# Splitting the 768 columns of a layer's first weight matrix into 512 and 256 in place of 384 and 384

## The chip, the core and the metric

The kernel runs on one core of one Trainium2 chip. The metric is the time of one execution on the device in microseconds (us). The engines that matter here are PE (matrix products, with its own stream of weight loads), DVE and ACT (elementwise work); SP issues the loads from memory. They run side by side, each through its own list of instructions in order, and wait for each other by semaphores. PE writes its results to PSUM, which has 8 banks of 128 partitions by 512 fp32 columns.

## What is computed

A small graph network over 128 nodes of 768 features and 2,048 edges: a first block with layer norm, three message-passing layers and attention of 8 heads, then a graph attention block. The part that matters here is the loop over the three layers:

```python
nodes = node_features @ Wn.T + bn
for l in range(L):                                  # L = 3
    msgs = nodes[src] + nodes[dst] + edge_proj
    agg = jax.ops.segment_sum(msgs, dst, num_segments=n)
    combined = jnp.concatenate([nodes, agg], axis=-1)   # 128 x 1536
    h = combined @ W1[l].T + b1[l]                      # 128 x 768
    h = _layernorm(h, ln_g[l], ln_b[l])
    h = jax.nn.relu(h)
    h = h @ W2[l].T + b2[l]
    nodes = h + nodes
```

## The kernel before

All weights of the first block stream through a ring of 8 slots in SBUF; SP loads one slot (1,152 KB, a "group") at a time, when its last content has been split. A group holds two jobs. A job is 3 blocks of 128 rows of a weight matrix by 384 columns (`JU` = 3, `HF` = 384). To keep fp32 accuracy with fast matmuls, each weight job is split in two parts: ACT casts it to `w_hi` in the rounded type fp32r (`high`, line 775), DVE subtracts and stores the rest as `w_lo` (`low`, line 1018). The activations are split likewise (`nodesT_hi`, `nodesT_lo`, `aggT_hi`, `aggT_lo`). PE then makes nine matmuls for a job (`products`): three of hi x `w_hi` (line 360), three of hi x `w_lo` (line 363), three of lo x `w_hi` (line 369), and reports the job in `job_used`. There are four buffers of split weights (`JSLOTS` = 4), so the cast of job j waits until job j - 4 has been used.

A layer has 12 jobs. The first eight (here k0 to k7) are `combined @ W1.T`, 12 blocks of 128 rows by two halves of columns: half 0 accumulates in bank 0, half 1 in bank 1. k0 and k1 take the first half of the nodes' rows for bank 0 and bank 1, k2 and k3 the second half; then k4 and k5 are the two parts of the aggregate for bank 0, k6 and k7 those for bank 1. Behind k0 PE turns the second half of the nodes and makes the aggregate products (line 505).

```python
for half in range(2):
    bank = banks[half]
    agg_job(bank, l, j0 + 4 + 2 * half, 0)
    agg_job(bank, l, j0 + 5 + 2 * half, 1)
```

Then comes the hand-over to layer norm. DVE takes statistics of bank 0 when k5 is used and of bank 1 when k7 is used (`stats_half`, line 976), combines them (line 979), ACT takes the root (line 731), DVE the reciprocal (line 983) and then the normalised values `xhat` in three pieces of 128, 256 and 384 columns (`normalise`, line 986). PE turns each piece (line 392), ACT applies scale, shift and relu (line 741) and the last four jobs of the layer, the product with W2, begin in `first_chunks` (lines 428 to 435). While the statistics run, PE does the biases of the next product (line 350), adds the nodes through an identity product (line 547) and four warming matmuls (`keep_warm`, line 380).

The order on each engine is written by hand. DVE's order in a layer is: splits of k2, nodes' low part, two sums of the aggregate, split of k3, low part of the aggregate's first half (line 1015), split of k4, low part of the second half, splits of k5, k6, k7 and of the first W2 job, then the statistics.

Of the kernel before, what the change touches and what calls it, by code (L numbers as in the profile page):

```python
# [63 lines left out]
def build(nc, x, idx, ef, wstream, we, wo, biases, small_in, out):  # L64
    ctx = ExitStack()
    with ctx:
# [3 lines left out]
        def sem(name):  # L70
# [4 lines left out]

        ring = sb("ring", [128, SLOTS, GU, HF])
        we_sb = sb("we_sb", [128, DE // 128, D])
# [3 lines left out]
        assert wo_slot + wo_slots <= SLOTS  # L81
        wo_sb = ring[:].rearrange("p s u f -> p (s u f)")[
            :, wo_slot * GU * HF:wo_slot * GU * HF + C * D].rearrange("p (c f) -> p c f", c=C)
# [31 lines left out]
        w_lo = sb("w_lo", [128, JSLOTS, JU, HF], F32R)  # L115
        x_sb = sb("x_sb", [128, D])
# [222 lines left out]
        def _(pe):  # L339
            bias_seen = []  # L340

            def bias(bank, name, at, start=False):
# [7 lines left out]
                pe.matmul(bank[:, 0:HF], pick[:, p // 32, :], brow[:, c + at:c + at + HF],  # L350
                          start=start, stop=False)

            def products_hi(bank, j, his, his_ready=None, before=0, start=False):

                js = j % JSLOTS
                pe.wait_ge(hi_ready, j + 1)
                for i in range(JU):
                    if his_ready is not None:
                        pe.wait_ge(his_ready, before + i + 1)
                    pe.matmul(bank[:, 0:HF], his[i], w_hi[:, js, i, :], start=start and i == 0, stop=False)  # L360
                pe.wait_ge(lo_ready, j + 1)
                for i in range(JU):
                    pe.matmul(bank[:, 0:HF], his[i], w_lo[:, js, i, :], start=False, stop=False)  # L363

            def products_lo(bank, j, los, act_lo, stop=False):

                pe.wait_ge(*act_lo)
                for i in range(JU):
                    mm = pe.matmul(bank[:, 0:HF], los[i], w_hi[:, j % JSLOTS, i, :],  # L369
                                   start=False, stop=stop and i == JU - 1)  # L370
# [50 lines left out]
            def first_chunks(ver, j0):  # L421

                js, ks = j0 % JSLOTS, (j0 + 1) % JSLOTS
                pe.wait_ge(hi_ready, j0 + 2)
                pe.wait_ge(lo_ready, j0 + 1)
                for i in range(HC):
                    pe.wait_ge(hT_hi_ready, C * ver + i + 1)
                    pe.matmul(banks[2][:, 0:HF], hT_hi[:, i, :], w_hi[:, js, i, :], start=False, stop=False)
                    pe.matmul(banks[2][:, 0:HF], hT_hi[:, i, :], w_lo[:, js, i, :], start=False, stop=False)
                    pe.matmul(banks[3][:, 0:HF], hT_hi[:, i, :], w_hi[:, ks, i, :], start=False, stop=False)  # L430
                    if i == 0:
                        xhat_turn(ver, (2,))
                pe.wait_ge(lo_ready, j0 + 2)
                for i in range(HC):
                    pe.matmul(banks[3][:, 0:HF], hT_hi[:, i, :], w_lo[:, ks, i, :], start=False, stop=False)

# [288 lines left out]
        def _(act):  # L725
# [49 lines left out]
            def high(j):  # L775

                g, part = j // 2, j % 2
# [67 lines left out]
            def wo_high(k):  # L845
                act.wait_ge(in_wo, 16)
                act.wait_ge(job_used, JOBS + k - JSLOTS + 1)
                nc.scalar.copy(w_hi[:, (JOBS + k) % JSLOTS, :, :], wo_chunk(k)).then_inc(hi_ready, 1)

# [94 lines left out]
        def _(dve):  # L944
# [73 lines left out]
            def low(j):  # L1018

                g, part = j // 2, j % 2  # L1020
                dve.wait_ge(hi_ready, j + 1)
                V.tensor_tensor(w_lo[:, j % JSLOTS, :, :], ring[:, g % SLOTS, part * JU:(part + 1) * JU, :],  # L1022
                                w_hi[:, j % JSLOTS, :, :].bitcast(F32), ALU.subtract).then_inc(lo_ready, 1)

# [43 lines left out]
            for l in range(L):  # L1068
# [16 lines left out]
                normalise(1 + l, [banks[0][:, 0:HF], banks[1][:, 0:HF]])  # L1085
                low(j0 + 9)
# [216 lines left out]
```

## Time and profile before

| | |
|---|---|
| median of 3 runs | 155.58 us (155.18 to 156.13) |
| the profiled execution | 155.35 us |
| its span, first to last instruction | 153.3 us |
| PE busy | 145.4 us, 971 matmuls |
| PE weight loads busy | 135.5 us |
| DVE busy | 129.5 us, 223 instructions |
| ACT busy | 112.1 us, 210 instructions |
| read from memory | 36.52 MB |

The times of the profile count from the first instruction of one profiled execution; what lies outside its span (2 us) is start and end. A matmul's record goes from the start of its stream to the arrival of its last result, so records of matmuls that follow each other overlap; the distance of their starts is what one costs.

### The profile page before, as it was taken

Reading aid. Unit: us, or ns where it says so; the run is one execution under the profiler, and the core shown is the slowest. Engines: PE = TensorE matmul, PEld = TensorE weight load, DVE = VectorE, ACT = ScalarE, POOL = GpSimd, SP = SyncE. Lnnn points to the kernel's source line nnn. Section 1 sums busy time; section 2 is a strip of 40 time slices with the busy share of each in tenths; the row PEclk is TensorE's granted clock in tenths of the full one; section 3 lists DMA queues with packets and bytes.
Section 4 is the critical chain, followed back from the end, with each engine's and each line's share of the span. In section 5 each row is a group of like instructions: output and inputs, shape, how many; then the busy total and the mean of one; then the engine's idle time right before and its main releaser. Section 6 shows DMA issues by size and latency. Waiting matters only on the chain.

```text
span 153.3 us, 2637 instructions
## 1 busy us (share of the span) xinstructions
PE 145.4 (95%) x971; PEld 135.5 (88%) x971; DVE 129.5 (84%) x223; ACT 112.1 (73%) x210; POOL 3.8 (2%) x16
## 2 busy tenths in 40 slices
PE   6999999999999999999999999999999999989980
PEld 6988999999869999959999987999999999969870
DVE  6986886999879699978889988969795997877584
ACT  3059705996597799869599759689679597638972
POOL 6000300000000000000000000000000000000000
PEclk9999999999999999999999999999999999999999
DMA  4999699999999999996777893096000000000002
GB/s 123 394 420 395 201 425 433 430 418 423 423 423 421 415 423 426 423 421 189 277 260 289 329 418 154 0 322 295 4 0 2 0 0 0 4 0 0 0 0 103
DMA packets 5857, 37.12 MB, mean 242 GB/s; under 512 B 1044, under 2 KB 1622, under 8 KB 2390
## 3 DMA queue, kind: packets, MB, share of 16 engines
q1 hardware_dynamic: 5625, 36.77, 60.4%
q10 hardware_dynamic: 221, 0.20, 0.4%
q8 instruction: 7, 0.11, 0.3%
q14 instruction: 4, 0.03, 0.1%
HBM read 36.52 MB, written 0.39 MB: 241 GB/s over the span
## 4 chain that ended last, share of the span: by engine, by line
PE 76%; DVE 13%; ACT 7%; issue 2%; ACTq 0%; DVEq 0%
PE bank L369 19%; PE bank L360 17%; PE bank L363 17%; PE bank L505 3%; DVE xhat L986 3%; PE bank L392 2%; ACT shared L912 2%; DVE stats L976 2%; DVE shared L964 2%; ACT shared L903 2%; PE bank L350 2%; PE bank L595 2%; PE bank L398 2%; DVE shared L995 2%; ACT ring L922 2%
## 5 line engine op out<-in xcount | busy, mean ns | idle before, releaser
L1022 DVE TENSOR_TENSOR w_lo<-ring,w_hi 128x1152 fp32r<-128x1152 f32 x52 | 68.9, 1353 | 4.1 <-ACT w_hi L781 3.8
L781 ACT CAST w_hi<-ring 128x1152 fp32r<-128x1152 f32 x52 | 59.0, 1162 | 8.3 <-DMA ring<-wstream 4.6
L369 PE MATMUL bank<-w_hi,aggT_lo 128*128 128x384 f32 x90 | 20.7, 344 | 0.0
L360 PE MATMUL bank<-w_hi,nodesT_hi 128*128 128x384 f32 x78 | 19.6, 358 | 0.1
L363 PE MATMUL bank<-w_lo,nodesT_hi 128*128 128x384 f32 x78 | 17.8, 335 | 0.0
L369 PE MATMUL bank<-w_hi,nodesT_lo 128*128 128x384 f32 x78 | 17.8, 335 | 0.0
L360 PE MATMUL bank<-w_hi,aggT_hi 128*128 128x384 f32 x72 | 16.9, 342 | 0.0
L363 PE MATMUL bank<-w_lo,aggT_hi 128*128 128x384 f32 x72 | 16.4, 336 | 0.0
L369 PEld LDWEIGHTS bank<-w_hi,aggT_lo 128*128 128x128 f32 x90 | 15.5, 188 | 0.4
L360 PEld LDWEIGHTS bank<-w_hi,nodesT_hi 128*128 128x128 f32 x78 | 13.3, 189 | 0.8 <-ACT nodesT_hi L843 0.4
L363 PEld LDWEIGHTS bank<-w_lo,nodesT_hi 128*128 128x128 f32 x78 | 13.8, 188 | 0.2
L369 PEld LDWEIGHTS bank<-w_hi,nodesT_lo 128*128 128x128 f32 x78 | 13.9, 188 | 0.0
L360 PEld LDWEIGHTS bank<-w_hi,aggT_hi 128*128 128x128 f32 x72 | 12.5, 188 | 0.4
L363 PEld LDWEIGHTS bank<-w_lo,aggT_hi 128*128 128x128 f32 x72 | 12.7, 188 | 0.1
L731 ACT ACTIVATE std<-mv,eps 128x1 f32<-128x1 f32 x5 | 1.5, 294 | 13.4 <-DVE mv L979 13.4
L380 PEld LDWEIGHTS bank<-ones 128*128 128x128 bf16 x82 | 7.1, 127 | 2.5 <-POOL ones L318 1.3
L380 PE MATMUL bank<-ones 128*128 128x128 bf16 x82 | 7.8, 272 | 1.3 <-POOL ones L318 1.3
L409 PE MATMUL bank<-shared 128*128 128x128 f32 x64 | 7.9, 279 | 0.0
L409 PEld LDWEIGHTS bank<-shared 128*128 128x128 f32 x64 | 7.6, 195 | 0.0
L392 PE MATMUL bank<-ident,xhat 128*128 128x128 f32 x30 | 5.9, 291 | 1.3 <-DVE xhat L986 0.7
L1001 DVE TENSOR_TENSOR nodesT_lo<-bank,nodesT_hi 128x384 fp32r<-128x384 f32 x8 | 4.4, 555 | 2.7 <-ACT nodesT_hi L759 2.7
L759 ACT CAST nodesT_hi<-bank 128x384 fp32r<-128x384 f32 x8 | 3.9, 483 | 3.8 <-PE bank L398 3.8
(145 smaller groups left out, 227.9 us busy)
## 6 DMA issues: line engine op xcount, KB each, us to landing
ring<-wstream SPq DMA_DIRECT2D x26, 1152.0 KB, 10.2
ring<-wo SPq DMA_DIRECT2D x1, 2304.0 KB, 8.5
shared<-ef SPq DMA_DIRECT2D x4, 512.0 KB, 6.2
we_sb<-we SPq DMA_DIRECT2D x1, 768.0 KB, 4.6
x_sb<-x SPq DMA_DIRECT2D x1, 384.0 KB, 4.7
out<-ring SPq DMA_DIRECT2D x3, 128.0 KB, 1.7
small<-small_in ACTq DMA_DIRECT2D x1, 161.0 KB, 4.0
brow<-bias_p SPq DMA_DIRECT2D x6, 6.0 KB
```

Of the source, the lines that this page charges most:

```text
L360: pe.matmul(bank[:, 0:HF], his[i], w_hi[:, js, i, :], start=start and i == 0, stop=False)
L363: pe.matmul(bank[:, 0:HF], his[i], w_lo[:, js, i, :], start=False, stop=False)
L369: mm = pe.matmul(bank[:, 0:HF], los[i], w_hi[:, j % JSLOTS, i, :], start=False, stop=stop and i == JU - 1)
L380: pe.matmul(banks[bank][:, 0:128], ones[:], ones[:], start=True, stop=True)
L392: mm = pe.transpose(turned(n, c)[1], xhat[:, c * 128:(c + 1) * 128], ident[:])
L409: mm = pe.matmul(banks[k][:, 0:128], ef_sb[:, j, k * 128:(k + 1) * 128], oh_dst[:, j, :], start=j == 0, stop=j == ET - 1)
L505: mm = pe.matmul(banks[6 + half][:, c % HC * 128:(c % HC + 1) * 128], nodes[:, c * 128:(c + 1) * 128], mixT[:], start=True, stop=True)
L759: nc.scalar.copy(nodesT_hi[:, half * HC:(half + 1) * HC, :], bank3(4 + half, HC)).then_inc(nodesT_hi_ready, 1)
L781: nc.scalar.copy(w_hi[:, j % JSLOTS, :, :], ring[:, g % SLOTS, part * JU:(part + 1) * JU, :]).then_inc(hi_ready, 1)
L986: V.tensor_scalar(xhat[:, a * 128:b * 128], halves[half][:, at:at + (b - a) * 128], mv[:, 0:1], rstd[:, 0:1], ALU.subtract, ALU.mult).then ...
L1001: V.tensor_tensor(nodesT_lo[:, cs, :], bank3(4 + half, HC), nodesT_hi[:, cs, :].bitcast(F32), ALU.subtract).then_inc(nodesT_lo_ready, 1)
L1022: V.tensor_tensor(w_lo[:, j % JSLOTS, :, :], ring[:, g % SLOTS, part * JU:(part + 1) * JU, :], w_hi[:, j % JSLOTS, :, :].bitcast(F32), ALU ...
```

## The change

W1's columns are cut at 512 in place of 384. The jobs k0, k2, k4, k6 have 512 columns and accumulate in bank 0, the jobs k1, k3, k5, k7 have 256 and accumulate in bank 1. The four aggregate jobs now alternate between the banks too: k4 and k5 are the first part for bank 0 and bank 1, k6 and k7 the second part. Casts and subtractions of these jobs work on 1,536 and 768 elements a partition in place of 1,152; a group of the ring holds one job of 512 and one of 256 columns, in the same number of bytes. The buffers of split weights are now four tensors, two of them 512 columns wide. The statistics of bank 0 cover 512 columns and wait for k6, those of bank 1 cover 256 and wait for k7. The third piece of `xhat`, columns 384 to 768, lies in both banks and is written by two instructions. All other jobs (Wn, W2, Wqkv, Wo) keep 384 columns.

```diff
+FIRST = (512, 256)
...
-        w_hi = sb("w_hi", [128, JSLOTS, JU, HF], F32R)
+        w_hi = [sb(f"w_hi{i}", [128, JU * wide], F32R) for i, wide in enumerate((FIRST[0], HF, FIRST[0], HF))]
...
+        def width(j):
+
+            in_layer = (j - J_N) % J_L
+            return FIRST[in_layer % 2] if J_N <= j < J_N + L * J_L and in_layer < J_1 else HF
...
             def products_hi(bank, j, his, his_ready=None, before=0, start=False):
 
-                js = j % JSLOTS
+                out = bank[:, 0:width(j)]
                 pe.wait_ge(hi_ready, j + 1)
                 for i in range(JU):
                     if his_ready is not None:
                         pe.wait_ge(his_ready, before + i + 1)
-                    pe.matmul(bank[:, 0:HF], his[i], w_hi[:, js, i, :], start=start and i == 0, stop=False)
+                    pe.matmul(out, his[i], high_part(j)[:, i, :], start=start and i == 0, stop=False)
...
-                bias(h0, "1", l * D, start=True)
-                bias(h1, "1", l * D + HF, start=True)
+                bias(h0, "1", l * D, start=True, wide=FIRST[0])
+                bias(h1, "1", l * D + FIRST[0], start=True, wide=FIRST[1])
...
-                for half in range(2):
-                    bank = banks[half]
-                    agg_job(bank, l, j0 + 4 + 2 * half, 0)
-                    agg_job(bank, l, j0 + 5 + 2 * half, 1)
+                for part in range(2):
+                    agg_job(h0, l, j0 + 4 + 2 * part, part)
+                    agg_job(h1, l, j0 + 5 + 2 * part, part)
...
-                nc.scalar.copy(w_hi[:, j % JSLOTS, :, :],
-                               ring[:, g % SLOTS, part * JU:(part + 1) * JU, :]).then_inc(hi_ready, 1)
+                nc.scalar.copy(high_part(j), loaded(j)).then_inc(hi_ready, 1)
...
-            def normalise(n, halves):
+            def normalise(n, halves, cut=HF):
+
                 dve.wait_ge(std_ready, n + 1)
                 link(V.reciprocal(rstd[:], std[:]))
                 for a, b, _ in PIECES[n]:
-                    half, at = a // HC, a % HC * 128
-                    V.tensor_scalar(xhat[:, a * 128:b * 128], halves[half][:, at:at + (b - a) * 128],
-                                    mv[:, 0:1], rstd[:, 0:1], ALU.subtract, ALU.mult).then_inc(xhat_ready, 1)
+                    for src, first, last in ((halves[0], 0, cut), (halves[1], cut, D)):
+                        at, end = max(a * 128, first), min(b * 128, last)
+                        if at < end:
+                            ins = V.tensor_scalar(xhat[:, at:end], src[:, at - first:end - first],
+                                                  mv[:, 0:1], rstd[:, 0:1], ALU.subtract, ALU.mult)
+                    ins.then_inc(xhat_ready, 1)
...
-                dve.wait_ge(job_used, j0 + J_1 - 2)
-                link(stats_half(0, banks[0][:, 0:HF]))
+                h0, h1 = banks[0][:, 0:FIRST[0]], banks[1][:, 0:FIRST[1]]
+                dve.wait_ge(job_used, j0 + J_1 - 1)
+                link(stats_half(0, h0))
                 dve.wait_ge(job_used, j0 + J_1)
-                link(stats_half(1, banks[1][:, 0:HF]))
+                link(stats_half(1, h1))
```

PE's list before, the four aggregate jobs k4 to k7 of a layer (three rows a job, x3 is three matmuls):

```order
L360 MATMUL bank<-w_hi,aggT_hi 128x384 x3
L363 MATMUL bank<-w_lo,aggT_hi 128x384 x3
L369 MATMUL bank<-w_hi,aggT_lo 128x384 x3
L360 MATMUL bank<-w_hi,aggT_hi 128x384 x3
L363 MATMUL bank<-w_lo,aggT_hi 128x384 x3
L369 MATMUL bank<-w_hi,aggT_lo 128x384 x3
L360 MATMUL bank<-w_hi,aggT_hi 128x384 x3
L363 MATMUL bank<-w_lo,aggT_hi 128x384 x3
L369 MATMUL bank<-w_hi,aggT_lo 128x384 x3
L360 MATMUL bank<-w_hi,aggT_hi 128x384 x3
L363 MATMUL bank<-w_lo,aggT_hi 128x384 x3
L369 MATMUL bank<-w_hi,aggT_lo 128x384 x3
```

The same place after the change, where line 380 stands for 360, 383 for 363 and 389 for 369:

```order
L380 MATMUL bank<-w_hi,aggT_hi 128x512 x3
L383 MATMUL bank<-w_lo,aggT_hi 128x512 x3
L389 MATMUL bank<-w_hi,aggT_lo 128x512 x3
L380 MATMUL bank<-w_hi,aggT_hi 128x256 x3
L383 MATMUL bank<-w_lo,aggT_hi 128x256 x3
L389 MATMUL bank<-w_hi,aggT_lo 128x256 x3
L380 MATMUL bank<-w_hi,aggT_hi 128x512 x3
L383 MATMUL bank<-w_lo,aggT_hi 128x512 x3
L389 MATMUL bank<-w_hi,aggT_lo 128x512 x3
L380 MATMUL bank<-w_hi,aggT_hi 128x256 x3
L383 MATMUL bank<-w_lo,aggT_hi 128x256 x3
L389 MATMUL bank<-w_hi,aggT_lo 128x256 x3
```

The count of matmuls stays and the widths alternate; k5 and k6 have changed places between the banks.

DVE's list before, from the split of k4 to the first split behind the hand-over (the four splits in one row are k5, k6, k7 and the first W2 job):

```order
L1022 TENSOR_TENSOR w_lo<-ring,w_hi 128x1152
L1015 TENSOR_TENSOR aggT_lo<-xhat,aggT_hi 128x384
L1022 TENSOR_TENSOR w_lo<-ring,w_hi 128x1152
L1015 TENSOR_TENSOR aggT_lo<-xhat,aggT_hi 128x384
L1022 TENSOR_TENSOR w_lo<-ring,w_hi 128x1152 x4
L976 BN_STATS stats<-bank 128x6 x2
L979 BN_AGGR mv<-stats 128x2
L983 RECIPROCAL rstd<-std 128x1
L986 TENSOR_SCALAR xhat<-bank,mv,rstd 128x128
L986 TENSOR_SCALAR xhat<-bank,mv,rstd 128x256
L986 TENSOR_SCALAR xhat<-bank,mv,rstd 128x384
L1022 TENSOR_TENSOR w_lo<-ring,w_hi 128x1152
```

The same place after the change, beginning with the split of k5, with line 1042 for 1022, 993 for 976 and 1006 for 986:

```order
L1042 TENSOR_TENSOR w_lo<-ring,w_hi 128x768
L1042 TENSOR_TENSOR w_lo<-ring,w_hi 128x1536
L1042 TENSOR_TENSOR w_lo<-ring,w_hi 128x768
L1042 TENSOR_TENSOR w_lo<-ring,w_hi 128x1152
L993 BN_STATS stats<-bank 128x6 x2
L996 BN_AGGR mv<-stats 128x2
L1001 RECIPROCAL rstd<-std 128x1
L1006 TENSOR_SCALAR xhat<-bank,mv,rstd 128x128
L1006 TENSOR_SCALAR xhat<-bank,mv,rstd 128x256
L1006 TENSOR_SCALAR xhat<-bank,mv,rstd 128x128
L1006 TENSOR_SCALAR xhat<-bank,mv,rstd 128x256
L1042 TENSOR_TENSOR w_lo<-ring,w_hi 128x1152
```

The splits now go 768, 1536, 768 and 1152 elements, and `xhat` has a fourth instruction; nothing has changed its place.

## Rows read from the trace of the kernel before

**Rows 1.** The profile's page: busy time of the engines, PE's clock, the chain by engine.

```profile
PE 145.4 (95%) x971; PEld 135.5 (88%) x971; DVE 129.5 (84%) x223; ACT 112.1 (73%) x210; POOL 3.8 (2%) x16
...
PEclk9999999999999999999999999999999999999999
...
PE 76%; DVE 13%; ACT 7%; issue 2%; ACTq 0%; DVEq 0%
```

**Rows 2.** The chain of waits around layer 1's hand-over: start us, us, what, how many.

```profile
66.02 0.58 DVE stats L976
...
68.31 0.44 PE bank L392 x2
```

**Rows 3.** PE in order of time, layer 1: start us, us, engine, line, operation, tiles, shapes, count.

```profile
60.01 0.68 PE L363 MATMUL bank<-w_lo,aggT_hi 128*128 128x384 f32 x3
...
61.57 0.70 PE L363 MATMUL bank<-w_lo,aggT_hi 128*128 128x384 f32 x3
...
62.63 0.68 PE L360 MATMUL bank<-w_hi,aggT_hi 128*128 128x384 f32 x3
...
64.19 0.68 PE L360 MATMUL bank<-w_hi,aggT_hi 128*128 128x384 f32 x3
...
66.09 1.45 PE L547 MATMUL bank<-nodes,ident 128*128 128x384 f32 x4
67.38 0.39 PE L380 MATMUL bank<-ones 128*128 128x128 bf16 x4
67.86 0.33 PE L392 MATMUL bank<-ident,xhat 128*128 128x128 f32 x1
```

**Rows 4.** DVE in order of time, same stretch; in brackets idle time before, and what ended it.

```profile
51.41 0.56 DVE L1001 TENSOR_TENSOR nodesT_lo<-bank,nodesT_hi 128x384 fp32r<-128x384 f32 x1 [0.66 <-ACT nodesT_hi L759]
...
57.84 0.55 DVE L1015 TENSOR_TENSOR aggT_lo<-xhat,aggT_hi 128x384 fp32r<-128x384 f32 x1
58.31 1.35 DVE L1022 TENSOR_TENSOR w_lo<-ring,w_hi 128x1152 fp32r<-128x1152 f32 x1
...
60.04 5.16 DVE L1022 TENSOR_TENSOR w_lo<-ring,w_hi 128x1152 fp32r<-128x1152 f32 x4
65.12 0.56 DVE L976 BATCH_NORM_STATS2 stats<-bank 128x6 f32<-128x384 f32 x1
66.02 0.57 DVE L976 BATCH_NORM_STATS2 stats<-bank 128x6 f32<-128x384 f32 x1 [0.34 <-PE bank L369]
...
67.39 1.45 DVE L986 TENSOR_SCALAR xhat<-bank,mv,rstd 128x128 f32<-128x128 f32 x3
```

**Rows 5.** All engines in order of time, 68.7 to 69.5 us.

```profile
68.79 0.19 PEld L428 LDWEIGHTS bank<-w_hi,aggT_hi 128*128 128x128 f32 x1 [0.28 <-issue]
68.83 0.41 PE L428 MATMUL bank<-w_hi,aggT_hi 128*128 128x384 f32 x1
...
69.08 0.33 PE L429 MATMUL bank<-w_lo,aggT_hi 128*128 128x384 f32 x1
...
69.42 0.27 PE L392 MATMUL bank<-ident,xhat 128*128 128x128 f32 x1
```

**Rows 6.** ACT in order of time, layer 1 and the hand-over behind it.

```profile
54.13 2.23 ACT L781 CAST w_hi<-ring 128x1152 fp32r<-128x1152 f32 x2
56.24 0.96 ACT L765 CAST aggT_hi<-xhat 128x384 fp32r<-128x384 f32 x2
...
66.86 0.29 ACT L731 ACTIVATE std<-mv,eps 128x1 f32<-128x1 f32 x1 [1.26 <-DVE mv L979]
67.06 1.14 ACT L781 CAST w_hi<-ring 128x1152 fp32r<-128x1152 f32 x1
```

**Rows 7.** DVE and PE in order of time, layer 2, k4.

```profile
83.07 1.35 DVE L1022 TENSOR_TENSOR w_lo<-ring,w_hi 128x1152 fp32r<-128x1152 f32 x1
...
84.77 0.68 PE L363 MATMUL bank<-w_lo,aggT_hi 128*128 128x384 f32 x3
```

**Rows 8.** Groups of instructions by shape: busy us, mean ns; the aggregate product.

```profile
L505 PE MATMUL bank<-mixT,nodes 128*128 128x128 f32 x36 | 4.5, 275 | 0.0
```

More of the change, by code:

```diff
@@ L73, in build @@
         banks = [ctx.enter_context(nc.psum_tensor(f"bank{i}", [128, 512], F32)) for i in range(8)]
-        ring = sb("ring", [128, SLOTS, GU, HF])
+        ring = sb("ring", [128, SLOTS, GU * HF])
         we_sb = sb("we_sb", [128, DE // 128, D])
@@ L81, in build @@
         assert wo_slot + wo_slots <= SLOTS
-        wo_sb = ring[:].rearrange("p s u f -> p (s u f)")[
+        wo_sb = ring[:].rearrange("p s f -> p (s f)")[
             :, wo_slot * GU * HF:wo_slot * GU * HF + C * D].rearrange("p (c f) -> p c f", c=C)
@@ L112, in late @@
             return flat if len(shape) == 2 else flat.rearrange("p (a b) -> p a b", a=shape[1])
-        w_hi = sb("w_hi", [128, JSLOTS, JU, HF], F32R)
-        w_lo = sb("w_lo", [128, JSLOTS, JU, HF], F32R)
+        w_hi = [sb(f"w_hi{i}", [128, JU * wide], F32R) for i, wide in enumerate((FIRST[0], HF, FIRST[0], HF))]
+        w_lo = [sb(f"w_lo{i}", [128, JU * wide], F32R) for i, wide in enumerate((FIRST[0], HF, FIRST[0], HF))]
         x_sb = sb("x_sb", [128, D])
@@ L246, in bank3, with in_columns, high_part, low_part @@
             return banks[b][:, 0:n * 128].rearrange("p (c n) -> p c n", c=n)
+        def width(j):
+            in_layer = (j - J_N) % J_L
+            return FIRST[in_layer % 2] if J_N <= j < J_N + L * J_L and in_layer < J_1 else HF
+        def in_columns(flat, j):
+            return flat[:, 0:JU * width(j)].rearrange("p (u f) -> p u f", u=JU)
+        def high_part(j):
+            return in_columns(w_hi[j % JSLOTS], j)
+        def low_part(j):
+            return in_columns(w_lo[j % JSLOTS], j)
+        def loaded(j):
+            g, at = j // 2, j % 2 * JU * width(j - 1)
+            return in_columns(ring[:, g % SLOTS, at:], j)
         def nodes_done(ver, half):
@@ L340, in _, with bias @@
             bias_seen = []
-            def bias(bank, name, at, start=False):
+            def bias(bank, name, at, start=False, wide=HF):
                 p, c = BIAS[name]
@@ L349, in bias @@
                         pe.wait_ge(in_brow[i], 48)
-                pe.matmul(bank[:, 0:HF], pick[:, p // 32, :], brow[:, c + at:c + at + HF],
+                pe.matmul(bank[:, 0:wide], pick[:, p // 32, :], brow[:, c + at:c + at + wide],
                           start=start, stop=False)
             def products_hi(bank, j, his, his_ready=None, before=0, start=False):
-                js = j % JSLOTS
+                out = bank[:, 0:width(j)]
                 pe.wait_ge(hi_ready, j + 1)
@@ L359, in products_hi @@
                         pe.wait_ge(his_ready, before + i + 1)
-                    pe.matmul(bank[:, 0:HF], his[i], w_hi[:, js, i, :], start=start and i == 0, stop=False)
+                    pe.matmul(out, his[i], high_part(j)[:, i, :], start=start and i == 0, stop=False)
                 pe.wait_ge(lo_ready, j + 1)
                 for i in range(JU):
-                    pe.matmul(bank[:, 0:HF], his[i], w_lo[:, js, i, :], start=False, stop=False)
+                    pe.matmul(out, his[i], low_part(j)[:, i, :], start=False, stop=False)
             def products_lo(bank, j, los, act_lo, stop=False):
@@ L368, in products_lo @@
                 for i in range(JU):
-                    mm = pe.matmul(bank[:, 0:HF], los[i], w_hi[:, j % JSLOTS, i, :],
+                    mm = pe.matmul(bank[:, 0:width(j)], los[i], high_part(j)[:, i, :],
                                    start=False, stop=stop and i == JU - 1)
@@ L421, in first_chunks @@
             def first_chunks(ver, j0):
-                js, ks = j0 % JSLOTS, (j0 + 1) % JSLOTS
                 pe.wait_ge(hi_ready, j0 + 2)
@@ L427, in first_chunks @@
                     pe.wait_ge(hT_hi_ready, C * ver + i + 1)
-                    pe.matmul(banks[2][:, 0:HF], hT_hi[:, i, :], w_hi[:, js, i, :], start=False, stop=False)
-                    pe.matmul(banks[2][:, 0:HF], hT_hi[:, i, :], w_lo[:, js, i, :], start=False, stop=False)
-                    pe.matmul(banks[3][:, 0:HF], hT_hi[:, i, :], w_hi[:, ks, i, :], start=False, stop=False)
+                    pe.matmul(banks[2][:, 0:HF], hT_hi[:, i, :], high_part(j0)[:, i, :], start=False, stop=False)
+                    pe.matmul(banks[2][:, 0:HF], hT_hi[:, i, :], low_part(j0)[:, i, :], start=False, stop=False)
+                    pe.matmul(banks[3][:, 0:HF], hT_hi[:, i, :], high_part(j0 + 1)[:, i, :], start=False, stop=False)
                     if i == 0:
@@ L434, in first_chunks @@
                 for i in range(HC):
-                    pe.matmul(banks[3][:, 0:HF], hT_hi[:, i, :], w_lo[:, ks, i, :], start=False, stop=False)
+                    pe.matmul(banks[3][:, 0:HF], hT_hi[:, i, :], low_part(j0 + 1)[:, i, :], start=False, stop=False)
             def nodes_product(ver, j0):
@@ L775, in high @@
             def high(j):
-                g, part = j // 2, j % 2
+                g = j // 2
                 act.wait_ge(in_slot[g % SLOTS], 16 * (g // SLOTS + 1))
@@ L847, in wo_high @@
                 act.wait_ge(job_used, JOBS + k - JSLOTS + 1)
-                nc.scalar.copy(w_hi[:, (JOBS + k) % JSLOTS, :, :], wo_chunk(k)).then_inc(hi_ready, 1)
+                nc.scalar.copy(high_part(JOBS + k), wo_chunk(k)).then_inc(hi_ready, 1)
             def v_out(g):
@@ L1018, in low @@
             def low(j):
-                g, part = j // 2, j % 2
                 dve.wait_ge(hi_ready, j + 1)
-                V.tensor_tensor(w_lo[:, j % JSLOTS, :, :], ring[:, g % SLOTS, part * JU:(part + 1) * JU, :],
-                                w_hi[:, j % JSLOTS, :, :].bitcast(F32), ALU.subtract).then_inc(lo_ready, 1)
+                V.tensor_tensor(low_part(j), loaded(j), high_part(j).bitcast(F32), ALU.subtract).then_inc(lo_ready, 1)
             def hT_low(n, part):
@@ L1079, in _ @@
                     low(j0 + j)
-                dve.wait_ge(job_used, j0 + J_1 - 2)
-                link(stats_half(0, banks[0][:, 0:HF]))
+                h0, h1 = banks[0][:, 0:FIRST[0]], banks[1][:, 0:FIRST[1]]
+                dve.wait_ge(job_used, j0 + J_1 - 1)
+                link(stats_half(0, h0))
                 dve.wait_ge(job_used, j0 + J_1)
-                link(stats_half(1, banks[1][:, 0:HF]))
+                link(stats_half(1, h1))
                 aggregate_stats()
-                normalise(1 + l, [banks[0][:, 0:HF], banks[1][:, 0:HF]])
+                normalise(1 + l, [h0, h1], FIRST[0])
                 low(j0 + 9)
@@ L1123, in wo_low @@
             def wo_low(k):
-                js = (JOBS + k) % JSLOTS
                 dve.wait_ge(hi_ready, JOBS + k + 1)
-                V.tensor_tensor(w_lo[:, js, :, :], wo_chunk(k), w_hi[:, js, :, :].bitcast(F32),
+                V.tensor_tensor(low_part(JOBS + k), wo_chunk(k), high_part(JOBS + k).bitcast(F32),
                                 ALU.subtract).then_inc(lo_ready, 1)
@@ L1265, in units, with group, quarters @@
         return w.T.reshape(i // 128, 128, o // HF, HF).transpose(2, 0, 1, 3)
+    def group(*jobs):
+        return np.concatenate([u.transpose(1, 0, 2).reshape(128, -1) for u in jobs], 1)
+    def quarters(w):
+        u = units(w)
+        return [group(u[0, c:c + HC], u[1, c:c + HC]) for c in (0, HC)]
     pre = "L0_gnn_"
-    quarters = lambda u: [u[0, 0:HC], u[1, 0:HC], u[0, HC:C], u[1, HC:C]]
-    stream = quarters(units(a[pre + "Wn"]))
+    stream = quarters(a[pre + "Wn"])
     for l in range(L):
-        u = units(a[pre + "W1"][l])
-        stream += quarters(u) + [u[0, C:], u[1, C:]]
-        stream += quarters(units(a[pre + "W2"][l]))
+        rows = a[pre + "W1"][l].T.reshape(2 * C, 128, D)
+        stream += [group(rows[c:c + HC, :, :FIRST[0]], rows[c:c + HC, :, FIRST[0]:]) for c in range(0, 2 * C, HC)]
+        stream += quarters(a[pre + "W2"][l])
     q0, q1, k0, k1, v0, v1 = units(a[pre + "Wqkv"])
-    stream += [q0[0:HC], k0[0:HC], q0[HC:C], k0[HC:C], q1, k1, v0, v1]
-    stream = np.concatenate(stream)
+    stream += [group(q0[0:HC], k0[0:HC]), group(q0[HC:C], k0[HC:C])]
+    stream += [group(u[0:HC], u[HC:C]) for u in (q1, k1, v0, v1)]
     twice = lambda m: np.concatenate([m, m])
@@ L1284 @@
                               for i, j in zip(EF_LOADS, EF_LOADS[1:])]),
-        "wstream": stream.reshape(GROUPS, GU, 128, HF).transpose(0, 2, 1, 3),
+        "wstream": np.stack(stream),
         "we": a[pre + "We"].T.reshape(DE // 128, 128, D).transpose(1, 0, 2),
```

4 lines of the change are left out of this document (2 added, 2 removed).

## The prediction

> **What bounds the kernel now.** I read the page first: PE is busy 95% of the span at a clock that stays at its upper level, 2.4 GHz, in all 40 slices, and the chain of waits gives PE 76%, DVE 13% and ACT 7% [rows 1]. So most of the time is matmul streaming and the rest a few hand-overs. The chain in time order shows the hand-over of layer 1: the last matmul of the layer's jobs, then on DVE the statistics from 66.02, and after mean, deviation, reciprocal and normalisation the turn of xhat at 68.31 [rows 2]. It comes three times, once a layer. PE fills it with work that waits for nothing (biases, identity products, four warming matmuls) and is short only at its end: the filler is over at 67.38 + 0.39 = 67.77, the first turn starts at 67.86 and by the chain takes until 68.75 for want of xhat pieces [rows 2, 3]. What is cut from the DVE chain is cut from the end.
>
> Inside the layer PE sets the pace, with DVE close behind: from 57.84 to 65.68 DVE's rows follow each other without an idle note, each starting as the one before ends, and only the second statistics instruction waited, 0.34 us, for PE [rows 4]. So I cost the change twice: on PE's columns, and on DVE's order. I name the eight W1 jobs of a layer k0 to k7; k6 is the one from 62.63, k7 that from 64.19 [rows 3].
>
> **PE's columns.** A job is nine matmuls. From 62.63 to 64.19 nine take 1.56 us, 173 ns each for 384 columns [rows 3]. Streaming alone is 384 columns at 2.4 GHz, 160 ns; 13 ns are left over. After the change 108 matmuls (3 layers x 4 jobs x 9) have 512 columns and 108 have 256, in place of 216 with 384. If the 13 ns are fixed for each matmul, the new ones cost 213 + 13 = 227 and 107 + 13 = 120 ns: the pair costs 347, twice 173. If they are a rate (0.452 ns a column), 231 and 116: again 347. A price made of a constant and a slope gives **0 us**, since the count of matmuls and the sum of columns stay. Bound below: another form leaves less over. The four passes of the fp32 identity product take 66.09 to 67.38, 322 ns each, for 384 columns at half speed, 320 ns [rows 3]. With 2 ns in place of 13 for the new shapes alone the pair would cost 324: 108 x 23 ns = 2.5 us less. Bound above: the weight load could show behind a short matmul. It is recorded at 0.19 us, longer than 0.173. But where a load starts at 68.79 with its matmul waiting, that matmul takes 0.41 from 68.83 where the next takes 0.33, so its stream began at about 68.91, some 0.11 after the load's start [rows 5]. And the 36 passes of the 128-column aggregate product, each with its own load, are busy for 4.5 us in three runs of twelve: (4.5 - 3 x 0.275)/33 = 111 ns apart [rows 8]. 0.11 is below 0.120. I take 0 for the columns. The bias matmuls of 384 and 384 become 512 and 256 in the same way.
>
> The Trainium skill ("TensorE: Matmul & The Clock Gate", section "Back-to-back issue gap") puts the isolated gap at N/2.4 + 2.5 ns, which is 162.5 ns here where the rows have 173, so the trace does not agree for this form; the change in the sum is 0 by either. Its section "LDWEIGHTS (loading the stationary operand)" has P/1.2, an estimate of 107 ns for 128 columns; by that rule, and the 0.11 us of the rows agrees with it, a 256-column matmul is only just long enough to hide a load.
>
> **The statistics.** Today the last job fills bank 1 with 384 columns, and the instruction on it takes 0.57 us [rows 4]. It becomes 256 columns. The price of a DVE column: splits of 1152 columns start (5.16 - 1.35)/3 = 1.27 us apart, an instruction of 384 columns and its follower 58.31 - 57.84 = 0.47; 0.80/768 is 1.04 ns [rows 4]. 128 columns less save 0.133 us in each layer: **-0.40 us**. All later links of the chain start from this one. Bounds: 0, if DVE is late for another reason, and 0.57, if all its time went by columns.
>
> The other statistics instruction grows to 512 columns, 0.56 + 0.13 = 0.69 us, and now waits for k6, one short job before the end. k7 ends at 64.19 + 1.56 = 65.75; k6 ends nine short matmuls earlier, 65.75 - 1.08 = 64.67, and is visible 0.27 later (65.75 to 66.02), at 64.94. The instruction starts today at 65.12, behind the split of the job after k7. If that comes as before, it ends at 65.81, ahead of 66.02: the idle 0.34 shrinks to 0.2, cost **0**. Without that cover it would cost up to 0.13 a layer.
>
> **The normalisation.** Three xhat instructions become four, since columns 384 to 768 now lie in two banks. The fixed part of a DVE instruction is 1.27 - 1.20 = 0.07 us. Only the third piece ends later, and PE turns it at 69.42, where the three end at 67.39 + 1.45 = 68.84 [rows 4, 5]: cover of 0.5, cost **0** (0.2 in all without it). The next split starts 0.07 later; behind 68.84 its 1.35 us end at about 70.2, and the first matmuls that need it follow nine others and three turns from 68.83 on, at 70.7 or later: covered too.
>
> **The order of the splits.** ACT's cast and DVE's subtraction of a job follow its width. 128 columns of width are 384 elements a partition: 0.40 us on DVE. On ACT two casts of 1152 take 2.23 and two of 384 take 0.96 [rows 6], so at 0.8 ns a column 0.31 us. After each pair all is even again, within a pair it is not. k2's cast is 0.31 longer behind a k1 cast that is 0.31 shorter, so its split starts where it did (or 0.09 later, if a short cast saves only 0.22) and is 0.40 longer; k3's gives that back; k4's takes it again. k4's split ends at 58.31 + 1.35 = 59.66, and its first user, the first w_lo matmul, starts at 60.01: 0.35 between them [rows 3, 4]. The split will end 0.40 to 0.49 later. PE starts k4 when it did, as k0 to k3 have the same sum, and reaches the w_lo matmul 3 x 53 ns = 0.16 later. That leaves 0.02 to 0.11. How much is needed, k5 shows: its split ends at 60.04 + 1.35 = 61.39 and its user starts at 61.57, on time to 0.01: 0.16 to 0.18 [rows 3, 4]. So k4 stalls for 0.05 to 0.16 in every layer; layer 2 has the same distance, 84.42 to 84.77 [rows 7]. I take 0.07, near the case where k2 is not late: **+0.2 us**. k6's split, 0.45 later too, ends today at 60.04 + 2 x 1.27 + 0.08 = 62.66 for a user at 62.63 + 0.52 = 63.15: 0.49 + 0.16 - 0.45 = 0.20, enough. Behind DVE's k4 split waits the low part of the second half of the aggregate, which k5 needs today and k6 after the change: no cost.
>
> The cast of the third job behind k7 takes k6's buffer: it can start only 0.5 us later than now, but ACT idles 1.26 us ahead of the deviation at 66.86 [rows 6] (0.5 a layer if it didn't). k0's wider split lies under the 0.66 us that DVE idles before 51.41 [rows 4]. The turn of the nodes behind k0 comes 0.48 later, and k1 is as much shorter. SP's loads keep their sizes and two jobs a slot: 0.
>
> **Sum.** The profiled execution took 155.35 us. -0.40 + 0.20 = -0.2: 155.15. The median of the runs shown, 155.58, is 0.23 above that execution; I forecast **155.3**, between both. The bounds of this case (-0.57 + 0.15 on 155.35, 0 + 0.48 on 155.58) are 154.9 and 156.1.
>
> **Rivals.**
> *The stalls give it all back.* k4 stalls by 0.16, k6 by 0.1, and the long statistics end after 66.02. For it: DVE without an idle note. Against it: after each pair it is even, and a stall of PE gives DVE time. 3 x 0.26 on 155.35, nothing saved: 156.1, within 1%.
> *A short matmul is no cheaper than its weight load* (the other side). If the 173 ns were set by the load of this operand type, 256 columns would still cost 173, and 512 cost 227: 108 x 53 ns = +5.7 us, 161. For it: 13 ns that columns don't explain, and a load recorded longer than the spacing. Against it: the 0.11 us at 68.79 and the 111 ns passes. It decides from 134 ns on (14 ns x 108 = 1.5 us).
> *The left-over cost is gone at the new shapes*: -2.5 us, 152.9. Only another form speaks for it.
> *The saving on the statistics doesn't arrive*, as something else paces the turn, such as ACT's cast at 67.06, 1.14 us long, ahead of the relus [rows 6]. It starts from the deviation, so it should move with it. 155.35 + 0.2: 155.6.
>
> **Chances.** The forecast's case 0.58, the stalls 0.14, no saving 0.10, the load's price 0.09 (0.01 of it small enough to stay within 1%), left-over gone 0.06, and 0.03 for what I don't see, 0.02 of it slow. A measurement of this kernel can tell about 1% from no change, 154.0 to 157.1. Faster 0.07, same 0.83, slower 0.10. The range, 154.4 to 156.5, leaves out the two matmul rivals and the unseen and takes in the rest.
>
> **What would show it.** Right: spacings near 227 and 120 ns, a pair of jobs in 3.12 us; the second statistics instruction at 0.43 us, and the first turn that much earlier after the last job; the first w_lo matmul of k4 late by 0.05 to 0.16; four xhat rows, the third turn not waiting. Wrong: pairs of jobs in 3.6 us (load-bound) or 2.9, short statistics that wait for the long ones, or idle PE ahead of k6 or k2.

## The result and the profile after

| | before | after |
|---|---|---|
| median of 20 runs | 155.59 us | 155.24 us |
| range | 155.18 to 156.13 | 154.92 to 155.81 |
| the profiled execution | 155.35 us | 154.97 us |
| its span | 153.3 us | 153.2 us |

The ratio is 0.9977, 95% interval 0.9966 to 0.9988: a gain of 0.2 to 0.5 us, well under the 1% that was called the same. The forecast was 155.3 us. The span scatters less than the time: its median is 153.2 us in the 20 executions of the changed kernel, where the kernel before has 153.4 in each of the three groups of 17 to 34 executions that it was measured in later. The profiled execution of the kernel before, with 153.3, is one of its shortest.

The page of the changed kernel, in the parts that answer to [rows 1]:

```profile
PE 145.2 (95%) x968; PEld 131.2 (86%) x971; DVE 130.0 (85%) x226; ACT 112.1 (73%) x210; POOL 3.8 (2%) x16
...
PEclk9999999999999999999999999999999999999999
...
PE 76%; DVE 13%; ACT 7%; issue 2%; ACTq 0%; DVEq 0%
```

At this level little has moved. There are three more DVE instructions. The weight loads are as many (971), and busy 4.3 us less. Three matmul records are missing in this trace (968 for 971 loads). The real change shows only in the stretches. PE in order of time, layer 1, to be read against [rows 3]:

```profile
59.47 0.86 PE L380 MATMUL bank<-w_hi,aggT_hi 128*128 128x512 f32 x3
60.17 0.89 PE L383 MATMUL bank<-w_lo,aggT_hi 128*128 128x512 f32 x3
60.90 0.86 PE L389 MATMUL bank<-w_hi,aggT_lo 128*128 128x512 f32 x3
61.59 0.52 PE L380 MATMUL bank<-w_hi,aggT_hi 128*128 128x256 f32 x3
...
62.67 0.86 PE L380 MATMUL bank<-w_hi,aggT_hi 128*128 128x512 f32 x3
63.37 0.85 PE L383 MATMUL bank<-w_lo,aggT_hi 128*128 128x512 f32 x3
64.06 0.84 PE L389 MATMUL bank<-w_hi,aggT_lo 128*128 128x512 f32 x3
64.74 0.52 PE L380 MATMUL bank<-w_hi,aggT_hi 128*128 128x256 f32 x3
...
66.15 1.45 PE L565 MATMUL bank<-nodes,ident 128*128 128x384 f32 x4
67.44 0.39 PE L400 MATMUL bank<-ones 128*128 128x128 bf16 x4
67.78 0.33 PE L412 MATMUL bank<-ident,xhat 128*128 128x128 f32 x1
```

Three things are to be read here. From the start of k6 to the identity product it took 66.09 - 62.63 = 3.46 us before [rows 3] and takes 66.15 - 62.67 = 3.48 now: the pair of jobs is 0.02 dearer. k4 and k5 take 62.67 - 59.47 = 3.20. k4's second group, the first to need the late split, starts at 60.17, 0.70 behind the first as its columns ask, but it takes 60.90 - 60.17 = 0.73, where k6's second group takes 64.06 - 63.37 = 0.69: the wait lies inside the group. And from the identity product to the first turn it was 67.86 - 66.09 = 1.77 [rows 3] and is 67.78 - 66.15 = 1.63.

DVE in order of time, same stretch, against [rows 4]:

```profile
57.80 0.55 DVE L1036 TENSOR_TENSOR aggT_lo<-xhat,aggT_hi 128x384 fp32r<-128x384 f32 x1
58.26 1.75 DVE L1042 TENSOR_TENSOR w_lo<-ring,w_hi 128x1536 fp32r<-128x1536 f32 x1
59.93 0.55 DVE L1036 TENSOR_TENSOR aggT_lo<-xhat,aggT_hi 128x384 fp32r<-128x384 f32 x1
60.40 4.75 DVE L1042 TENSOR_TENSOR w_lo<-ring,w_hi 128x768 fp32r<-128x768 f32 x4
65.08 0.69 DVE L993 BATCH_NORM_STATS2 stats<-bank 128x6 f32<-128x512 f32 x1
66.08 0.43 DVE L993 BATCH_NORM_STATS2 stats<-bank 128x6 f32<-128x256 f32 x1 [0.31 <-PE bank L389]
...
67.31 1.63 DVE L1006 TENSOR_SCALAR xhat<-bank,mv,rstd 128x128 f32<-128x128 f32 x4
```

The statistics behind the last job take 0.43 in place of 0.57, those of the wide bank 0.69 and still end ahead of 66.08. k4's split ends at 58.26 + 1.75 = 60.01, and PE's w_lo group starts at 60.17. Behind the hand-over, all engines:

```profile
68.72 0.19 PEld L447 LDWEIGHTS bank<-w_hi,aggT_hi 128*128 128x128 f32 x1 [0.29 <-issue]
68.75 0.41 PE L447 MATMUL bank<-w_hi,aggT_hi 128*128 128x384 f32 x1
...
68.86 1.35 DVE L1042 TENSOR_TENSOR w_lo<-ring,w_hi 128x1152 fp32r<-128x1152 f32 x1
...
69.36 0.49 PE L412 MATMUL bank<-ident,xhat 128*128 128x128 f32 x3
```

The turn of the third piece is at 69.36, after the two matmuls ahead of it and without a wait, though that piece is ready only at 67.31 + 1.63 = 68.94.

### The profile page after: what moved, and what is told of

It reads as the page before. It is cut to its first block, busy times and chain, and to the rows that moved or that the text cites. A ratio compares the mean times of both kernels' runs of the same rounds, so it can differ in the third digit from the quotient of the medians.

```text
span 153.2 us, 2637 instructions
## 1 busy us (share of the span) xinstructions
PE 145.2 (95%) x968; PEld 131.2 (86%) x971; DVE 130.0 (85%) x226; ACT 112.1 (73%) x210; POOL 3.8 (2%) x16
## 4 chain that ended last, share of the span: by engine, by line
PE 76%; DVE 13%; ACT 7%; issue 2%; ACTq 0%; DVEq 0%
PE bank L389 19%; PE bank L380 17%; PE bank L383 17%; PE bank L524 3%; DVE xhat L1006 3%; PE bank L412 2%; ACT shared L929 2%; DVE shared L981 2%; ACT shared L920 2%; DVE stats L993 2%; PE bank L613 2%; PE bank L418 2%; DVE shared L1016 2%; PE bank L370 2%; ACT ring L939 2%
## 5 line engine op out<-in xcount | busy, mean ns | idle before, releaser
L1042 DVE TENSOR_TENSOR w_lo<-ring,w_hi 128x1152 fp32r<-128x1152 f32 (+2 forms) x52 | 69.0, 1351 | 5.3 <-ACT w_hi L799 5.2
L799 ACT CAST w_hi<-ring 128x1152 fp32r<-128x1152 f32 (+2 forms) x52 | 58.8, 1159 | 8.9 <-PE bank L389 5.3
L389 PE MATMUL bank<-w_hi,aggT_lo 128*128 128x384 f32 (+2 forms) x90 | 20.7, 345 | 0.0
L380 PE MATMUL bank<-w_hi,nodesT_hi 128*128 128x384 f32 (+2 forms) x78 | 19.5, 357 | 0.1
L383 PE MATMUL bank<-w_lo,nodesT_hi 128*128 128x384 f32 (+2 forms) x78 | 17.8, 336 | 0.0
L389 PE MATMUL bank<-w_hi,nodesT_lo 128*128 128x384 f32 (+2 forms) x78 | 17.8, 336 | 0.0
L380 PE MATMUL bank<-w_hi,aggT_hi 128*128 128x384 f32 (+2 forms) x72 | 17.0, 344 | 0.0
L383 PE MATMUL bank<-w_lo,aggT_hi 128*128 128x384 f32 (+2 forms) x72 | 16.6, 338 | 0.0
L389 PEld LDWEIGHTS bank<-w_hi,aggT_lo 128*128 128x128 f32 x90 | 15.0, 189 | 1.1
L759 ACT ACTIVATE hT<-bank,small 128x128 f32<-128x128 f32 x18 | 6.6, 473 | 0.0
```

The costliest lines, as they stand in the source:

```text
L380: pe.matmul(out, his[i], high_part(j)[:, i, :], start=start and i == 0, stop=False)
L383: pe.matmul(out, his[i], low_part(j)[:, i, :], start=False, stop=False)
L389: mm = pe.matmul(bank[:, 0:width(j)], los[i], high_part(j)[:, i, :], start=False, stop=stop and i == JU - 1)
L759: nc.scalar.activation(out[:, c, :], src, ACT.Relu, scale=cols[:, l, c:c + 1], bias=cols[:, L + l, c:c + 1]).then_inc(done, 1)
L799: nc.scalar.copy(high_part(j), loaded(j)).then_inc(hi_ready, 1)
L1042: V.tensor_tensor(low_part(j), loaded(j), high_part(j).bitcast(F32), ALU.subtract).then_inc(lo_ready, 1)
```

## The experiments

All times are medians, all ratios against the kernel before on the same chip. Where no span of time is named, a number such as "k4 and k5" is the distance of starts in the trace, in layers 0, 1 and 2.

**The order of the jobs alone.** The changed kernel with equal widths; what is left of the change is the alternation of the aggregate jobs.

```diff
-FIRST = (512, 256)
+FIRST = (384, 384)
```

> 384 and 384 columns again, but the four aggregate jobs alternate between the banks as in the change. Theory (the gain is the narrower statistics behind the last job): nothing is narrower, the statistics of bank 0 now wait for k6, whose end is ahead of the 65.12 at which they start anyway, so 155.6 us, within 0.1 of before, PE's wait ahead of the first turn of xhat again 0.25 us. Rival (the alternation of the banks gives the gain): 155.25.

Ratio 1.0006 (0.9988 to 1.0024), 155.32 us beside 155.42 for the kernel before. PE in order of time, layer 1:

```profile
63.31 0.68 PE L380 MATMUL bank<-w_hi,aggT_hi 128*128 128x384 f32 x3
...
66.77 1.45 PE L565 MATMUL bank<-nodes,ident 128*128 128x384 f32 x4
...
68.54 0.33 PE L412 MATMUL bank<-ident,xhat 128*128 128x128 f32 x1
```

k6, k7 and the biases take 3.46 us again and the way from the identity product to the turn 1.77 again. (All rows are some 0.7 us later than in the trace of the kernel before, since this execution, of 156.22 us, reached the first layer 0.6 us later.) Both differences of the changed kernel come with the widths, none with the order, nor with the four separate buffers, which this kernel has too.

**Half of the step.**

```diff
-FIRST = (512, 256)
+FIRST = (448, 320)
```

> Half of the step: 448 and 320 columns. Theory (constant and slope on PE, the gain is columns of the last statistics): matmuls 200 and 147 ns apart, statistics 0.50 us, 0.067 saved in each layer, no stall at k4: 155.4, -0.2 against before. Rival (a price peculiar to 512 or 256 columns): the matmuls deviate from 187 + 13 and 133 + 13 ns, and the time doesn't lie midway.

Ratio 1.0001 (0.9991 to 1.0011), so the expected -0.2 us is not there. PE in order of time, layer 1:

```profile
62.65 0.77 PE L380 MATMUL bank<-w_hi,aggT_hi 128*128 128x448 f32 x3
63.25 0.77 PE L383 MATMUL bank<-w_lo,aggT_hi 128*128 128x448 f32 x3
63.86 0.77 PE L389 MATMUL bank<-w_hi,aggT_lo 128*128 128x448 f32 x3
64.47 0.60 PE L380 MATMUL bank<-w_hi,aggT_hi 128*128 128x320 f32 x3
...
66.14 1.45 PE L565 MATMUL bank<-nodes,ident 128*128 128x384 f32 x4
...
67.83 0.33 PE L412 MATMUL bank<-ident,xhat 128*128 128x128 f32 x1
```

The last leg is 67.83 - 66.14 = 1.69 or 1.70, halfway between 1.77 and 1.63: the statistics do what the theory says. But k6 takes (64.47 - 62.65)/9 = 202 ns a matmul, 16 over its streaming time of 187, and k6, k7 and the biases take 3.49 us, 0.03 more than with 384. The pairs k2, k3 and k4, k5 take 3.14 to 3.15 us where two jobs of 384 columns take 3.12, also 0.03 more. Nine such pairs in three layers make 0.2 us, and 3 x 0.067 = 0.2 are saved; for k0 and k1 the rows show no clear difference. The price in columns is not a constant and a slope: a matmul wider than 384 costs 2 to 3 ns more than that.

**The statistics twice.**

```diff
                 link(stats_half(1, h1))
+                link(stats_half(1, h1))
```

> The changed kernel, with the statistics of bank 1 taken twice, one after the other (the same result). Theory (this instruction is on the path one for one in all three layers): 0.43 + 0.03 us more in each, +1.4 against the changed kernel, 156.6. Rival (another chain, such as ACT's cast ahead of the relus, ends near it): clearly less than 1.4 more.

Ratio 1.0067 (1.0053 to 1.0080), 156.51 us; the changed kernel itself was measured at 0.9977 and 0.9984, so the second statistics cost 1.3 to 1.4 us. DVE and PE in order of time, layer 1:

```profile
66.49 0.90 DVE L993 BATCH_NORM_STATS2 stats<-bank 128x6 f32<-128x256 f32 x2 [0.26 <-PE bank L389]
```

```profile
66.56 1.45 PE L565 MATMUL bank<-nodes,ident 128*128 128x384 f32 x4
...
68.66 0.33 PE L412 MATMUL bank<-ident,xhat 128*128 128x128 f32 x1 [0.42 <-DVE xhat L1006]
```

0.90 in place of 0.43 on DVE, and 2.10 in place of 1.63 on PE: what is added to this instruction arrives at PE in full, 0.47 in each layer. What is taken off it arrives too, as the profile after shows: 0.14 less on DVE and 0.14 less from the identity product to the turn. No cast or relu takes its place.

**The short part first.** Bank 0 gets 256 columns and bank 1 gets 512; the buffers' widths change places.

```diff
-FIRST = (512, 256)
+FIRST = (256, 512)
...
-enumerate((FIRST[0], HF, FIRST[0], HF))
+enumerate((HF, FIRST[1], HF, FIRST[1]))
```

> The same cut the other way round: 256 columns in bank 0 and 512 in bank 1, so that the last job and the last statistics are the wide ones. Theory: the statistics behind the last job take 0.69 us, 0.13 more than before in each layer (+0.4), and the split of the wide k5 ends at 61.39 where its first user comes at 60.57 + 0.68 = 61.25 and needs 0.16 between them: a stall of 0.3 in each layer (+0.9). Together 156.9. Rival (only the statistics count, splits never stall): 156.0. Rival (any cut into a wide and a narrow part gains): 155.3.

Ratio 1.0238 (1.0219 to 1.0258), 159.18 us: +3.7, where the theory had +1.4. Its two terms are there. The last leg took 1.90 us in each layer, 0.13 more than before. And k5, now the wide one behind a short k4, waits for its split. In PE's order of layer 1 its first two groups take 0.80 and 0.81 us, where 0.70 and 0.69 are its columns:

```profile
62.45 0.86 PE L380 MATMUL bank<-w_hi,aggT_hi 128*128 128x512 f32 x3
63.25 0.96 PE L383 MATMUL bank<-w_lo,aggT_hi 128*128 128x512 f32 x3
64.06 0.85 PE L389 MATMUL bank<-w_hi,aggT_lo 128*128 128x512 f32 x3
```

k4 and k5 took 3.37 us in each layer, 0.24 more than before. What the theory lacked is a third place, ahead of the turn of the nodes:

```profile
53.53 0.52 PE L389 MATMUL bank<-w_hi,nodesT_lo 128*128 128x256 f32 x3
54.43 0.55 PE L418 MATMUL bank<-ident,nodes 128*128 128x128 f32 x3 [0.39 <-ACT nodes L773]
```

k0 is PE's cover while ACT copies the nodes' second half. Here the cover is 0.48 us shorter, and ACT's copy comes behind a cast of k1 that is 0.31 longer; by the spacing of its starts PE stood 0.55 us there. In the change of this case the same coupling works the other way: k0 is wide and k1 narrow. The three places make 3 x (0.13 + 0.24 + 0.55) = 2.8 of the 3.7 us. Most of the rest lies in the W2 jobs: from a layer's first W2 matmul to the next layer's k0 it takes 7.57 and 7.54 us, where it took 7.37. In layer 1 PE's row of low parts (line 389) starts 73.74 - 73.07 = 0.67 behind the row ahead of it, against 71.34 - 70.82 = 0.52 before the change. No run tests why.

**The short part first, nodes ahead of the cast.**

```diff
-                high(j0 + 13)
                 nodes_out(1 + l, 1)
+                high(j0 + 13)
```

The same in the start of layer 0.

> The short part first (256 in bank 0, 512 in bank 1), with ACT's copy of the second half of the nodes ahead of the cast of k1 instead of behind it. Theory (the 0.55 us that PE waits ahead of the turn of the nodes in the run with the short part first come from the copy behind a wide cast and under a short k0): the wait falls to under 0.1 us in every layer, -1.4 us or more against that run, 157.6, still above before by the wide statistics and the stall at k5. Rival (the wait is only the short k0): 0.3 us or more of it remain.

Ratio 1.0359 (1.0342 to 1.0377), 160.96 us: 1.8 us slower than the run before it, where 1.4 faster was expected. The wait ahead of the nodes' turn is gone as expected, since in layer 1 its turn starts at 54.39 straight behind the last matmul of k0. But the cast of k1 now starts later, and with it DVE's whole row of splits, which has no idle time to make up for it. PE in order of time, k3:

```profile
59.44 0.86 PE L380 MATMUL bank<-w_hi,nodesT_hi 128*128 128x512 f32 x3
60.81 0.98 PE L383 MATMUL bank<-w_lo,nodesT_hi 128*128 128x512 f32 x3 [0.51 <-DVE w_lo L1042]
```

1.37 us from group to group where 0.70 is the streaming. The wait moved from the nodes' turn to k3's split and grew on the way.

**The wide split first.** The changed kernel once more, and the same with DVE's split of k4 ahead of the aggregate's low part.

> The changed kernel once more, as the base for the runs beside it: 0.9977 of before within its interval, 155.1 to 155.3 us.

```diff
-                agg_low(l, 0)
                 low(j0 + 4)
+                agg_low(l, 0)
                 agg_low(l, 1)
```

> The changed kernel, with DVE's split of k4 ahead of the low part of the aggregate's first half instead of behind it. Theory (k4 waits for its split): the split ends 0.47 us earlier, k4 and k5 take 3.14 us in every layer instead of 3.20, 3.17 and 3.15, no idle PE at k4: -0.1 us against the changed kernel. Rival (the aggregate's low part, now 1.2 us later, becomes the wait): k4's third group of matmuls late, no gain or a loss.

The changed kernel came out at 0.9984 (0.9968 to 0.9999), 155.09 us, the swapped one at 0.9976 (0.9962 to 0.9990), 154.95 us. k4 and k5 take 3.14 us in all three layers with the swap; without it they took 3.17, 3.20 and 3.15 in the first profile of the changed kernel and 3.17, 3.15 and 3.15 in the second. PE in order of time, layer 1, with the swap:

```profile
59.45 0.86 PE L380 MATMUL bank<-w_hi,aggT_hi 128*128 128x512 f32 x3
60.14 0.85 PE L383 MATMUL bank<-w_lo,aggT_hi 128*128 128x512 f32 x3
60.83 0.84 PE L389 MATMUL bank<-w_hi,aggT_lo 128*128 128x512 f32 x3
```

The trace shows the wait at k4 gone and no new one above 0.02 us. Its price was only 0.04 to 0.10 us in sum, and the times can't tell the two kernels apart. The spans of the same executions can: the median of 12 is 153.3 us without the swap and 153.1 with it, and 153.4 in the kernel before, so the wait is worth what was expected or a little more.

**The same swap in the kernel before.**

> The same swap of two DVE instructions in the kernel before. Theory: k4's split has room there, so the swap gives nothing, within 0.05 us of before. Rival (the swap helps by itself): a gain as large as in the changed kernel.

Ratio 0.9996 (0.9982 to 1.0009), median span 153.4 us as in the kernel before: nothing gained. k4 and k5 took 3.17, 3.15 and 3.13 us, before it 3.13, 3.14 and 3.13. The swap helps only where k4's split is the late one.

**A copy ahead of the split of k4**, in the changed kernel and in the kernel before.

```diff
                 agg_low(l, 0)
+                V.tensor_copy(pad[:], ident[:])
                 low(j0 + 4)
```

> The changed kernel, with a copy of 128 columns into unused memory ahead of DVE's split of k4, about 0.2 us of DVE in each layer. Theory (the split of k4 has no room left after the change): k4 waits for nearly all of it, 0.2 more in each layer, +0.5 to +0.6 us against the changed kernel. Rival (the room is still there and the 0.06 us of the trace has another cause): less than 0.1 more.

> The kernel before, with the same copy of 128 columns ahead of the split of k4. Theory (before the change k4's split had 0.17 us of room): of the 0.2 us only about 0.03 to 0.05 reaches PE in each layer, k4 and k5 take at most 3.19 us, +0.1 us; in the changed kernel the same copy cost 0.33. Rival (the copy costs the same 0.33 wherever it stands, as DVE has no idle time there): +0.33.

The copy shifts the split by 0.13 or 0.14 us, less than the 0.2 that I had put down. DVE in order of time, layer 1, of the changed kernel with the copy:

```profile
58.45 0.22 DVE L1096 COPY pad<-ident 128x128 f32<-128x128 f32 x1
58.58 1.75 DVE L1043 TENSOR_TENSOR w_lo<-ring,w_hi 128x1536 fp32r<-128x1536 f32 x1
```

In the changed kernel the ratio was 1.0005 (0.9993 to 1.0016), 0.3 us above its run in the same group, and k4 and k5 took 3.31 us in each layer: 0.14 to 0.16 more than in the second profile, all of the copy. That is under the +0.5 to +0.6 expected, as the copy is shorter than was put down. In the kernel before it was 1.0011 (0.9992 to 1.0030), and k4 and k5 took 3.27, 3.22 and 3.26: 0.08 to 0.14 more. These medians can't tell +0.1 from +0.33, but the spans can: the median span rose from 153.4 to 153.8 us in the kernel before and from 153.3 to 153.6 or 153.7 in the changed one. So the rival was right and my theory of room before the change wrong: k4's split had room, but k5's had none, and what delays k4's split delays k5's. PE in order of time, layer 1, of the kernel before with the copy:

```profile
60.21 0.68 PE L364 MATMUL bank<-w_lo,aggT_hi 128*128 128x384 f32 x3
...
61.25 0.69 PE L361 MATMUL bank<-w_hi,aggT_hi 128*128 128x384 f32 x3
61.77 0.78 PE L364 MATMUL bank<-w_lo,aggT_hi 128*128 128x384 f32 x3
62.39 0.68 PE L370 MATMUL bank<-w_hi,aggT_lo 128*128 128x384 f32 x3
```

k4 goes on time (60.21), and k5's second group takes 0.62 us in place of 0.52. The row of splits as a whole had no room before the change either; the change moved the tight place from k5 to k4.

## Why the prediction was right, and where its terms were off

**The sum and what the trace has.** The forecast's sum was -0.40 + 0.20 + 0 = -0.2 us. The traces have, over three layers: the last leg 3 x 0.135 = -0.40; k4 and k5 beyond what their columns cost, 0.10 in place of 0.04, +0.06; the columns, +0.02 for each of the pairs k2 and k3, k4 and k5, k6 and k7, which is +0.17 for nine pairs (for k0 and k1, among other work, the rows show 0.01 at most). That is -0.17. At the first W2 matmul of layer 2 (93.57 before, 93.43 after, while the last Wn job starts at 24.50 and 24.51) the traces have -0.15, and the spans of the two profiled executions differ by 0.14. The median of 20 runs moved by -0.35, with an interval that reaches from -0.2 to -0.5, the second measurement by -0.25 (0 to -0.5), and the median span by -0.2 and -0.1. Direction and size agree; the median time moved a tenth or two more than the spans, and no run tells why.

**The statistics (-0.40): right.** 0.43 us was forecast and measured, the last leg of each layer is 0.13 to 0.14 shorter. The statistics twice show that the instruction is on the path one for one, so the rival in which the saving doesn't arrive is out. The other statistics instruction: forecast to take 0.69 us and to stay hidden, and so it is, with an idle time of 0.31 behind it where 0.2 was forecast.

**The columns (0): a term mis-sized.** The step was that a price made of a constant and a slope gives 0 us. The price isn't of that form. k6 takes (64.74 - 62.67)/9 = 230 ns for each of its 512-column matmuls, where 227 was worked out, and 256 columns take 119 for 120. The difference is in the first six matmuls of a job of 512 columns, (64.06 - 62.67)/6 = 232, and not in the last three, (64.74 - 64.06)/3 = 227. With 448 columns it is about as large, 202 ns for 200, but spread over all nine. It costs +0.2 us, nearly half of what the statistics save, and in the kernel with 448 and 320 all of it. Neither bound came near: the left-over cost did not vanish (-2.5), and a short matmul did not pay for its weight load (+5.7). At 256 columns the matmuls are 119 ns apart with a load recorded at 0.19 us each, so that the records of two loads overlap; the 0.11 us of [rows 5] had it right.

The Trainium skill ("TensorE: Matmul & The Clock Gate", section "LDWEIGHTS (loading the stationary operand)") puts a weight load at P/1.2 ns, an estimate of 107 ns for 128 columns. The spacing of 119 ns agrees with it. The section "Back-to-back issue gap" of the same page of the Trainium skill has N/2.4 + 2.5 ns for the isolated gap, an estimate of 109 and 216 ns for 256 and 512 columns. The trace, with 119 and 230, does not agree for this form.

**The stalls (+0.20): right in place, too large.** The wait is at k4, in every layer, as its split is the one that comes 0.4 later. It is 0.03, 0.06 and 0.01 us beyond the 3.14 us of two jobs without a wait. Forecast was 0.05 to 0.16, taken as 0.07 a layer. The split came at 60.01, not 0.40 to 0.49 but 0.35 later than 59.66 [rows 4], as k2's split wasn't late at all; that left 0.16 us to the user, just what k5 needs [rows 3, 4]. And the term is a difference: k4 and k5 had waited 0.04 us in sum before the change as well, on k5's split, and no longer do, which the forecast left out. The wide split first takes the wait away, which shows its cause.

The two small errors have opposite signs, so the sum of the forecast was as close as it was in part by luck.

**The rest.** Four xhat instructions take 1.63 us in place of 1.45, so one more costs 0.18 and not 0.07; it stays hidden, as forecast. ACT's idle time ahead of the deviation fell from 1.26 [rows 6] to 0.64, as the cast behind k6 starts later. The wide k0 in front and its turn of the nodes cost nothing (from a layer's first W2 matmul to k2 of the next it took 12.30 us before and 12.31 and 12.32 after), and the run with the short part first shows what this cover is worth: 0.55 us a layer when it fails. "The stalls give it all back" is out: k6 doesn't wait.

## What to carry to other kernels

Where a reduction can start only when a product is complete, cut the product unevenly, so that the part that ends last is the narrow one; the gain is the difference in columns at the reduction's price, once for each time it comes (here 0.13 us in each of three layers, of which the wide matmuls took back nearly half). The same cut taken the other way cost ten times the gain, as every wide piece of work also shifts what stands behind it in an engine's fixed order: look for each job's distance from split to user, and move the wide split forward if there is a choice. Don't take streaming time as a constant and a slope beyond the widths that a trace has shown.

## What the runs showed of the hardware

The fp32r matmuls of 256, 320, 384, 448 and 512 columns, with a weight load for each, came 119, 147, 173, 202 and 230 ns apart at 2.4 GHz: 12 to 14 ns over the streaming time up to 384 columns (107, 133 and 160 ns), 16 above. In a job of 512 columns the first six matmuls are slower (232 ns) than the last three (227 ns), which read the same `w_hi` as the first three; with 448 columns the three groups take 0.60, 0.61 and 0.61 us and show no such step. No run here tells why. The recorded length of a weight load, 0.19 us, is no floor for the spacing. A DVE statistics instruction took 0.43, 0.50, 0.57, 0.63 and 0.69 us for the same widths, some 1.0 ns a column.
